# Pair 0's adds ahead of a reciprocal root on GpSimd, and rounding copies moved from VectorE to ScalarE

### What is the reference?

```python
h = conv(x)          # 9 neighbouring embedding rows of each token id, times W, plus b
h = h + attn(layernorm(h))   # phases -> cos/sin features, causal sums over 256 tokens
h = h + ffn(layernorm(h))

def ffn(x):          # 8 experts, top-1 gate
    H = gelu(x @ W1 + b1)
    probs = softmax(H @ Wg + bg)
    assign = argmax(probs)
    out = 0
    for e in range(8):
        out += where(assign == e, probs[:, e] * (H @ Wd[e] + bd[e]), 0)
    return out
```

### What was edited?

On GpSimd the adds of pair 0 move ahead of the second norm's reciprocal root; the key remainder becomes a function; pair 2 waits until VectorE has scaled the rows of the first norm. On ScalarE four copies make `act_hi`, two ahead of the table load and the retrieved copy, two behind the logits; VectorE's four casts go. On VectorE the two halves of the scaling become one instruction, and that scaling and two remainders (`query_lo`, `act_lo`) use a tensor_tensor in place of a scalar_tensor_tensor.

```diff
--- before.py
+++ after.py
@@ -273,7 +273,7 @@
         chain_setup = sem("chain_setup")
 
 
-        LN_STEPS, SOFT_STEPS, ADD_STEPS, SETUP_STEPS = 7, 7, 8, 11
+        LN_STEPS, SOFT_STEPS, ADD_STEPS, SETUP_STEPS = 6, 7, 8, 11
         ZEROED, CONSTS_EARLY, CONSTS, FEATURE_LOADS, FFN_LOADS = 5, 6, 8, 23, 23
 
         block = ctx.enter_context(nc.Block())
@@ -444,8 +444,15 @@
                 G.tensor_tensor(rstd[s][:, :], variance[s][:, :], minus_half[:, :], ALU.pow)\
                     .then_inc(rstd_ready[s], 1)
 
+            def key_remainder(eng, g):
+
+                eng.wait_ge(feature_hi_ready, 2 * g + 1)
+                G.tensor_tensor(key_lo[:, :], feature["k"][:, :], key_hi[:, :].bitcast(fp32), ALU.subtract)\
+                    .then_inc(feature_ready, 1)
+
             def body(eng, i):
-                attend, ffn, more = runs(i, LAG_ATTEND), runs(i, LAG_FFN), runs(i + 1, LAG_CONV)
+                conv, attend, ffn, more = (runs(j, lag) for j, lag in
+                                           ((i, LAG_CONV), (i, LAG_ATTEND), (i, LAG_FFN), (i + 1, LAG_CONV)))
                 g = i - LAG_FFN
                 chain = Chain(eng, chain_adds, g, ADD_STEPS)
 
@@ -461,20 +468,21 @@
 
                 if more:
                     gather(eng, i + 1, 0, i)
+                if ffn:
+                    add_pair(0)
                 if attend:
                     inverse_root(eng, 2, i - LAG_ATTEND)
                 if more:
                     gather(eng, i + 1, 1, i)
                 if runs(i, LAG_FEATURES):
-                    eng.wait_ge(feature_hi_ready, 2 * (i - LAG_FEATURES) + 1)
-                    G.tensor_tensor(key_lo[:, :], feature["k"][:, :], key_hi[:, :].bitcast(fp32), ALU.subtract)\
-                        .then_inc(feature_ready, 1)
-                if ffn:
-                    add_pair(0)
+                    key_remainder(eng, i - LAG_FEATURES)
+                if ffn:
                     add_pair(1)
                 if runs(i, LAG_CONV):
                     inverse_root(eng, 1, i)
                 if ffn:
+                    if conv and not early(i):
+                        eng.wait_ge(chain_ln[1], (i + 1) * LN_STEPS)
                     add_pair(2)
                     add_pair(3)
                     chain.end()
@@ -551,6 +559,13 @@
                         wait_full(eng, job, i)
                         S.activation(halves(hidden, half), bank[BANK_OF[job]][:, :],
                                      ACT.Tanh, bias=hidden_b[:, 0:1]).then_inc(free[BANK_OF[job]], 1)
+
+                def round_act(n):
+                    if ffn:
+                        part, half = divmod(n, 2)
+                        cols = slice(half * HALF, (half + 1) * HALF)
+                        wait_taken(eng, f"up{n}", i)
+                        S.activation(act_hi[:, part, cols], act[:, part, cols], ACT.Copy).then_inc(split_hi, 1)
 
                 if isinstance(i, int) and i == LAG_FEATURES:
                     eng.wait_ge(s_feature_loads, 16 * FEATURE_LOADS)
@@ -579,6 +594,8 @@
                 later_windows(2)
                 if features:
                     normed_high(eng, 1, "attn_in", i)
+                round_act(0)
+                round_act(2)
                 if early(i):
                     copy_residual()
                 if ffn:
@@ -590,6 +607,8 @@
                     wait_full(eng, "gate", i)
                     S.activation(logits_ch[:, :], bank[BANK_OF["gate"]][:, :], ACT.Identity, bias=gate_b[:, 0:1])\
                         .then_inc(free[BANK_OF["gate"]], 1)
+                round_act(1)
+                round_act(3)
                 tanh(0)
                 later_windows(3)
                 tanh(1)
@@ -722,8 +741,8 @@
                 dve.wait_ge(sine_ready, 2 * g + 2)
                 V.tensor_copy(query_hi[:, :], feature["q"][:, :]).then_inc(feature_hi_ready, 1)
                 dve.wait_ge(feature_hi_ready, 2 * g + 2)
-                V.scalar_tensor_tensor(query_lo[:, :], feature["q"][:, :], 1.0, query_hi[:, :].bitcast(fp32),
-                                       ALU.mult, ALU.subtract).then_inc(feature_ready, 1)
+                V.tensor_tensor(query_lo[:, :], feature["q"][:, :], query_hi[:, :].bitcast(fp32),
+                                ALU.subtract).then_inc(feature_ready, 1)
 
             def norm_sums(eng, s, g):
 
@@ -743,12 +762,12 @@
 
             def norm_apply(eng, s, g):
 
+                chain = Chain(eng, chain_ln[s], g, LN_STEPS, done=5)
                 eng.wait_ge(rstd_ready[s], g + 1)
-                for half in range(2):
-                    at = slice(half * GT // 2, (half + 1) * GT // 2)
-                    V.scalar_tensor_tensor(scaled[s][:, :, half, :], tiles_of(h_all, g)[:, at, :], 1.0,
-                                           over_last(rstd[s][:, at], D), ALU.mult, ALU.mult)\
-                        .then_inc(chain_ln[s], 1)
+                chain(V.tensor_tensor(scaled[s][:, :, :, :].rearrange("p s h d -> p h s d"),
+                                      tiles_of(h_all, g).rearrange("p (h s) d -> p h s d", h=2),
+                                      over_last(rstd[s][:, :], D).rearrange("p (h s) d -> p h s d", h=2), ALU.mult))
+                chain.end()
 
             def normed_low(eng, s, job, i):
 
@@ -804,19 +823,12 @@
                     part, half = divmod(n, 2)
                     return ap[:, part, half * HALF:(half + 1) * HALF]
 
-                def split_high(*which):
-                    for n in which:
-                        if ffn:
-                            wait_taken(eng, f"up{n}", i)
-                            V.tensor_copy(act_part(act_hi, n), act_part(act, n)).then_inc(split_hi, 1)
-
                 def split_low(*which):
                     for n in which:
                         if ffn:
                             eng.wait_ge(split_hi, (i - LAG_FFN) * 4 + SPLIT_ORDER.index(n) + 1)
-                            V.scalar_tensor_tensor(act_part(act_lo, n), act_part(act, n), 1.0,
-                                                   act_part(act_hi, n).bitcast(fp32), ALU.mult, ALU.subtract)\
-                                .then_inc(split_ready, 1)
+                            V.tensor_tensor(act_part(act_lo, n), act_part(act, n), act_part(act_hi, n).bitcast(fp32),
+                                            ALU.subtract).then_inc(split_ready, 1)
 
                 if early(i - 1):
 
@@ -844,13 +856,10 @@
                 if attend:
                     mask_scores(1, 0)
                     mask_scores(1, 1)
-                split_high(0, 2)
                 if features and not early(i):
                     normed_low(eng, 1, "attn_in", i)
                 split_low(0)
-                split_high(1)
                 split_low(2)
-                split_high(3)
                 split_low(1)
                 if attend:
                     wait_full(eng, "retrieved_tok", i)
```

### What did one profiled run look like?

How to read it: one execution, slowest core, us unless ns; L and a number is a source line. 1 busy time by engine, 2 the same in 40 slices (tenths; PEclk the granted TensorE clock), 3 DMA queues, 4 the chain that set the end, 5 groups by cost and what they waited for, 6 DMA issues and landing times.

```text
span 634.9 us, 11637 instructions
## 1 busy us (share of the span) xinstructions
PE 563.0 (89%) x3690; PEld 380.3 (60%) x3690; DVE 480.4 (76%) x1001; ACT 344.7 (54%) x563; POOL 406.1 (64%) x435
## 2 busy tenths in 40 slices
PE   2876789999999999999999999999999999896875
PEld 2544557675656667676756566675767565563643
DVE  4035667797979888787979798887879797979662
ACT  1444476565756566565657565665656575543130
POOL 6560552967768595858677685958587764619437
PEclk9995989999999999999999999999999999989778
DMA  5740222232140313232321403132323200000000
GB/s 155 205 136 30 77 74 75 76 92 76 39 126 17 110 38 91 74 91 74 85 80 37 128 15 106 44 91 74 91 74 79 87 19 0 18 1 1 18 17 18
DMA packets 32891, 43.45 MB, mean 68 GB/s; under 512 B 24423, under 2 KB 24679, under 8 KB 32871
## 3 DMA queue, kind: packets, MB, share of 16 engines
q0 software_dynamic: 10240, 37.76, 20.5%
q1 hardware_dynamic: 22630, 5.43, 4.0%
HBM read 38.98 MB, written 4.19 MB: 68 GB/s over the span
## 4 chain that ended last, share of the span: by engine, by line
POOL 31%; PE 25%; issue 24%; ACT 8%; DVE 8%; DMA 1%; POOLq 1%; DVEq 1%
POOL window L428 14%; PE bank L1018 8%; POOL add L455 5%; PE bank L993 4%; POOL rstd L444 4%; DVE scaled L749 3%; POOL add L457 3%; ACT L586 3%; POOL key_lo L470 2%; PE bank L1141 2%; PE bank L1003 2%; PE bank L977 2%; POOL expert_out L458 2%; PE bank L969 2%; POOL carrier L425 1%
## 5 line engine op out<-in xcount | busy, mean ns | idle before, releaser
L428 POOL DMA_INDIRECT window<-in_emb,start x128 | 130.2, 1017 | 39.3 <-issue 36.9
L444 POOL TENSOR_TENSOR rstd<-variance,minus_half 128x8 f32<-128x8 f32 x32 | 54.2, 1693 | 106.5 <-DVE variance L742 106.5
L1018 PE MATMUL bank<-down_hi,act_hi 128*128 128x512 f32 x256 | 110.2, 431 | 4.6 <-DVE logits L868 3.4
L769 DVE TENSOR_TENSOR picked<-bank,weight 128x512 f32<-128x512 f32 x128 | 87.2, 690 | 30.7 <-PE bank L1018 26.9
L515 ACT ACTIVATE window_t<-bank 128x512 f32<-128x512 f32 (+1 forms) x156 | 87.5, 593 | 40.7 <-PE bank L993 40.6
L993 PE MATMUL bank<-ident,window 128*128 128x128 f32 (+1 forms) x640 | 97.3, 292 | 9.1 <-DVE picked L769 3.5
L1018 PE MATMUL bank<-down_lo,act_hi 128*128 128x512 f32 x256 | 104.6, 409 | 0.0
L1018 PE MATMUL bank<-down_hi,act_lo 128*128 128x512 f32 x256 | 104.1, 407 | 0.0
L455 POOL TENSOR_TENSOR add<-picked 128x512 f32<-128x512 f32 x64 | 83.6, 1306 | 11.6 <-DVE picked L769 11.5
L993 PEld LDWEIGHTS bank<-ident,window 128*128 128x128 f32 (+1 forms) x640 | 73.6, 149 | 28.2 <-issue 7.8
L1003 PE MATMUL bank<-window_t,conv_wt 128*64 128x512 f32 (+1 forms) x320 | 73.0, 602 | 1.5 <-ACT window_t L515 1.5
(11 more groups left out here) (159 smaller groups left out, 1065.6 us busy)
## 6 DMA issues: line engine op xcount, KB each, us to landing
out_h<-result SPq DMA_DIRECT2D x16, 256.0 KB
window<-in_emb,start POOLq DMA_INDIRECT x128, 3.9
picked<-in_wd SPq DMA_DIRECT2D x2, 256.0 KB
picked<-in_bd SPq DMA_DIRECT2D x16, 2.0 KB
picked<-in_conv_w SPq DMA_DIRECT2D x1, 144.0 KB
conv_wt<-in_conv_w SPq DMA_DIRECT2D x1, 128.0 KB
picked<-in_w SPq DMA_DIRECT2D x2, 64.0 KB
x_rows<-in_x SPq DMA_DIRECT2D x1, 64.0 KB, 1.9
```

Of the source, the lines that this page charges most:

```text
L428: eng.indirect_dma_start(out=window[:, t, 0:WINDOW], out_offset=None, in_=emb, in_offset=bass.IndirectOffsetOnAxis(ap=start8[:, t:t + 1], ...
L444: G.tensor_tensor(rstd[s][:, :], variance[s][:, :], minus_half[:, :], ALU.pow)\
L769: V.tensor_tensor(picked[:, t, :].rearrange("p (e d) -> p e d", e=EXPERTS), bank[BANK_OF[job]][:, :].rearrange("p (e d) -> p e d", e=EXPERTS),
L1018: last = T.matmul(bank[b][:, :], a[:, k, cols], w[:, k, :], start=(k == 0 and n == 0), stop=(k == 1 and n == 2))
```

### How long did it take before?

| | |
|---|---|
| median of the runs | 638.29 us |
| profiled execution, its own time | 636.9 us |
| its span in the trace | 634.9 us |
| TensorE matmul busy | 563.0 us (89%) |
| VectorE busy | 480.4 us (76%) |
| ScalarE busy | 344.7 us (54%) |
| GpSimd busy | 406.1 us (64%) |
| one round of the steady loop (GpSimd's rstd of the first norm, 299.60 to 334.59 us) | 34.99 us |
| TensorE busy in 300 to 335 us | 33.56 us |

### Did it help?

Change in run time: -1.2%.

| | before | after |
|---|---|---|
| median | 638.56 us (same chip) | 630.39 us (630.04 to 632.61) |
| ratio to before, 95% interval | | 0.9883 (0.9856 to 0.9909) |
| span of the profiled execution | 634.9 us | 627.9 us |
| start of the first norm's rstd in the first round with every stage | 124.76 us | 125.78 us |
| eleven rounds from there, each | 384.74 us, 34.98 | 380.67 us, 34.61 |

The kernel is 8.2 us faster. The traces differ by 7.0 us: 1.02 us lost before the loop, 4.07 us won in eleven rounds (0.37 us each), 3.95 us won from the last such start to the end.

What follows compares the result with a forecast made beforehand. TensorE was taken as nearly full, waiting only 1.40 us in a 34.99 us round; one gap of about 1.05 us would remain, saving 0.35 us over 13 rounds, about 4.5 us, giving 634.0 us, range 627.0 to 640.5.

Steps and rivals of the forecast that it cites:

- the adds would bring the first norm's variance and rstd about 0.8 us earlier: VectorE's mean_square, 1.12 us beside pair 1's add instead of about 0.17, is freed; variance and rstd come about 0.8 us earlier.
- pair 0's adds fit into GpSimd's idle 4.70 us ahead of the second rstd: On GpSimd in the steady loop, pair 0's adds go into its idle 4.70 us before rstd.
- the collision with mean_square didn't move along: Rival: pair 0's adds delay the second rstd, collision moves along, copies take 0.65 us each; 643.5 us; slower given 0.24.
- TensorE's gaps of 0.34 and 0.74 us, before window 1 and the scaled rows, close: In TensorE's steady loop, the two gaps that end on VectorE, 0.34 and 0.74 us, should close.
- the one of 0.32 us before the transposes of `retrieved` becomes about 1.05 us: TensorE's third gap, ending on ScalarE, is the only one left: about 1.05 us instead of 1.40 us in three.
- the two early copies cost about 1.0 us on the path: On ScalarE between normed_hi and the table load, two copies add about 1.0 us on the path to the retrieved copy.
- the retrieved copy comes about 0.4 us earlier despite the copies: On ScalarE, Gelus 0.4 us earlier and 0.80 us idle used bring the retrieved copy about 0.4 us earlier.
- the sum of the loop, 0.35 us a round and about 4.5 us for 13 rounds: Steady loop: 0.35 us won a round, times 13 rounds, about 4.5 us in all.
- In filling and draining I put nothing: Outside the steady loop, in filling and draining, the prediction counted no gain or loss.
- TensorE wasn't waiting for the four casts: VectorE loses four casts, which TensorE wasn't waiting for; no gain was counted for them.

### Why was the prediction right, and what it missed?

The prediction was 634.0 us, in a range of 627.0 to 640.5; 630.39 us was measured. The main cause of the gain is the new place of pair 0's adds on GpSimd, with the wait behind it: alone the two took the kernel to 619.39 us, 0.973 of the kernel before, 1.41 us less a round. The copies on ScalarE alone made it 1.0156 of the kernel before, 1.06 us more a round, and so took back three quarters of that.

- That the adds would bring the first norm's variance and rstd about 0.8 us earlier: right. They came 0.91 us earlier against the second norm's rstd, since mean_square no longer waited for pair 1's add (1.12 us before, 0.33 after). With the order changed alone a round lost 0.94 us, and the wait gave another 0.47 us.
- That pair 0's adds fit into GpSimd's idle 4.70 us ahead of the second rstd: right. The adds end at 319.99 us, the variance that this rstd needs at 320.01, so the adds delay it only through VectorE's last variance step, which took 0.40 us in place of 0.17. That rstd started 14.33 us ahead of the first norm's rstd before, 13.42 us after, so the collision with mean_square didn't move along. A new one came that the prediction didn't have: the scaling in one piece puts VectorE's small `start` copy beside pair 2's add, 1.20 us in place of 0.42, and TensorE loses 0.34 us ahead of the attention products.
- That TensorE's gaps of 0.34 and 0.74 us, before window 1 and the scaled rows, close, and the one of 0.32 us before the transposes of `retrieved` becomes about 1.05 us: the first two close, and the third is 1.07 us. That it is so near is luck. The prediction took the idle time for all that TensorE waits; closing the two gaps also brought some 0.4 us in the transposes around them, and 0.34 us went to the collision of the `start` copy. With both parts and VectorE's instructions as before, that collision is gone, the third gap is 1.41 us and the round is the same.
- That the two early copies cost about 1.0 us on the path: right, 1.06 us a round when they are put in alone. The prediction laid this to their place. With all four copies behind the logits most rounds took 34.67 us, no better: the gap moved to window 5. The four take 2.18 us, and ScalarE's two idle times there were 0.80 and 1.13 us, so they don't fit wherever they stand.
- That the retrieved copy comes about 0.4 us earlier despite the copies, and the sum of the loop, 0.35 us a round and about 4.5 us for 13 rounds: right, and by the mechanism. The copy came 7.76 us after the first Gelu of the round before and 7.34 us after it in the changed kernel, and the round follows this: eleven rounds measured lost 0.37 us each, 4.07 us.
- "In filling and draining I put nothing" is the step that failed. From the last of those starts to the end the kernel won 3.95 us, and before the first it lost 1.02 us. That is most of the 3.9 us that were missed (8.2 measured, 4.3 forecast); another 1.2 us is between the medians, 8.2 us apart, and the two traced executions, 7.0 us apart. The reason it gave, that TensorE wasn't waiting for the four casts, is true of the loop alone. In draining TensorE has less to do and VectorE is the chain: in the last round but one it does casts and remainders under GpSimd's adds, and the weight loads of expert products waited 5.3 us in that round for remainders (2.1 us in the changed kernel).

The timeline of that stretch in the kernel before:

```profile
576.54 1.02 DVE L787 TENSOR_TENSOR attn<-bank,mask 128x384 f32<-128x384 f32 x2 [1.03 <-PE bank L1061]
...
577.48 1.32 DVE L811 CAST act_hi<-act 128x512 fp32r<-128x512 f32 x2
...
578.72 1.76 DVE L817 SCALAR_TENSOR_TENSOR act_lo<-act,act_hi 128x512 fp32r<-128x512 f32 x1
...
582.14 1.51 DVE L811 CAST act_hi<-act 128x512 fp32r<-128x512 f32 x1
...
586.91 0.28 DVE L868 TENSOR_REDUCE logits<-bank 128x64 f32<-128x128 f32 x1
```

And in the changed kernel:

```profile
573.12 1.02 DVE L806 TENSOR_TENSOR attn<-bank,mask 128x384 f32<-128x384 f32 x2 [1.01 <-PE bank L1070]
...
574.22 1.72 DVE L830 TENSOR_TENSOR act_lo<-act,act_hi 128x512 fp32r<-128x512 f32 x2
...
580.67 0.28 DVE L877 TENSOR_REDUCE logits<-bank 128x64 f32<-128x128 f32 x1
```

From masks to logits VectorE needed 10.37 us before and 7.55 us after; 7.52 us with the copies alone, 8.95 us with the adds and the wait alone. In this round (from the second norm's rstd to the next one) the changed kernel won 3.74 us (31.31 to 27.57); the copies alone won 3.08 us there, the adds and the wait alone 2.66. The two don't add up there as they do in the loop, since both shorten the same stretch of VectorE. So the copies pay in draining and cost in the loop.

- Before the loop 1.02 us was lost, which the prediction had at nothing. It came in filling, ahead of any feed-forward work: a convolution of twenty matmuls took 6.55 us where it had taken 5.24 (4.51 in the loop), the clock being at its lower level for more of it (granted clock 0.68 over these matmuls, 0.86 before). Four other kernels show the same (6.59 to 6.63 us), the one with the adds' order alone among them, whose edit changes nothing that runs there; those with the copies alone or with the adds and the wait don't (5.12 and 5.44 us). So it isn't shown that the change causes it, and its cause stays open.

That GpSimd's adds hold mean_square and the `start` copy is told by their ends, which fall on the ends of the adds. The Trainium skill, GPSIMD Engine Reference, Key points, says that GpSimd shares its SBUF interfaces with VectorE and contends with VectorE instructions in a two-port mode or with two SBUF inputs. The traces agree: mean_square, with two SBUF inputs, took 1.12 us beside an add and about 0.17 us without one, and a cast of 128x512 took 0.41 to 1.51 us, while the picks, which read a bank of PSUM, took 0.69 us beside the adds too.

### What carries over to other kernels?

Look where a small instruction of one engine takes several times its usual duration and ends together with an instruction of another: moving the longer one into its own engine's idle time can be worth more than work saved elsewhere, here 0.94 us a round. Look again afterwards: a small change of timing put another small instruction beside an add, and the wait that TensorE had anyway hid it. Before work is moved off an engine that nothing waits for, ask whether the engine that takes it is waited for: the copies cost 1.06 us a round and only paid in draining. A kernel with filling and draining has another bottleneck in each, so every moved instruction is to be priced once for each stage.

### What did the runs show of the hardware?

- Small VectorE instructions (128x8) beside a GpSimd add ended with the GpSimd instruction, within 0.03 us (mean_square 332.79 and 332.76, and 331.62 and 331.61; `start` 302.91 and 302.88), and so took up to 1.12 and 1.21 us in place of 0.17. A scaling of 128x512, which takes 0.69 us alone, took 1.64 us and ended 0.55 us behind the add (305.77 and 305.22). Tensor_tensor and scalar_tensor_tensor were held nearly alike (act_lo 1.21 and 1.15 us).
- The two parts of the change added up in the loop within 0.03 us a round (-1.41, +1.06, together -0.38), but not in the last round but one of draining (2.66 and 3.08 us won alone, 3.74 together).
- Eight transposes in one run took 1.09 us, two runs of four 0.66 us each.
- In the kernel with all copies behind the logits the granted clock fell to 0.50 in three of eleven rounds. Ahead of the fall at about 279.3 us TensorE had waited 0.78 us at 276.3 us and had been in short 64-column products. The round was 1.56 us longer. Other kernels with gaps of up to 1.41 us in the loop kept 1.00.
